# A four-layer transformer kernel: first loads of a layer issued by the layer before it, expert batches run from one plan, the cross layer's head in another order

## What was changed

Tiles X, XN, C and WRAW and some semaphores now outlive a layer. A layer issues the first loads of the next one near its own end (the latent layer: rows and raw expert weights; the expert layer: context, the first weight slices and rows of cross; the cross layer: rows of self), and the context layers no longer wait for their last store. The expert layer becomes a plan, unrolled: raw weights in two halves, weight turns in units of 512 columns, 5 banks, two X tiles, two picks and two XT pairs, with norm, turn, route and pick of the next batch between the units; the rank loop is replaced by a maximum with ties broken by position; rows are scaled by ScalarE, the bias matmul comes last in a unit. In the cross layer's head the first query projection, the fold, V and part of K stand elsewhere, and the adds of its last step go to VectorE.

```diff
+        if s == 0:
+            put(tail, s, 0, ("V", 0, 0), ("V", 0, 1), ("K", 1, 1), ("fold",))
+            put(tail, s, 1, ("V", 0, 2), ("V", 0, 3))
...
+    put(front, steps - 4, 0, ("ahead",))
...
-    plan = [("load", 0), ("wload", 0), ("wload", 1)] + norm_items(latent, 0, KT) + [("wsplit", 0), ("wsplit", 1)]
-    if not latent:
-        plan += [("wload", 2), ("wload", 3)]
-    plan += [turn(0, "x", ch) for ch in range(2)] + [turn(0, "c", ch, g) for g in range(KT // 4) for ch in range(2)]
+    first = norm_items(latent, 0, KT)
+    turns = [turn(0, "x", ch) for ch in range(2)], [turn(0, "c", ch, g) for g in range(KT // 4) for ch in range(2)]
     if latent:
+        plan = [("load", 0), ("wload", 0), ("wload", 1)] + first + [("wsplit", 0), ("wsplit", 1)] + turns[0] + turns[1]
         plan += [("q", 0)] + [("kv", 0, t) for t in range(2)] + [("kT", 0, 0), ("kv", 0, 2), ("kv", 0, 3)]
     else:
-        plan += [("wsplit", 2), ("wsplit", 3)]
-        plan += [("q", 0), ("K", 0, 0), ("K", 0, 1)]
-        plan += [("max", 0, qt, i, h) for i in range(KT // 4) for qt in range(QT) for h in range(2)]
-        plan += [("fold",), ("shift", 0), ("K", 1, 0), ("K", 1, 1), ("q", 1)] + [("V", 0, t) for t in range(KT // 2)]
+        at = first.index(("newton", 0, "x", 0))
+        plan = [("constants",)] + first[:at] + [("wsplit", 0), ("wsplit", 1), ("wload", 2), ("wload", 3)] + turns[1][:2]
+        plan += first[at:] + turns[1][2:] + [("K", 0, 0), ("K", 0, 1)] + turns[0] + [("q", 0), ("wsplit", 2), ("wsplit", 3)]
+        maxima = [("max", 0, qt, i, h) for i in range(KT // 4) for qt in range(QT) for h in range(2)]
+        plan += maxima[:6] + [("K", 1, 0)] + maxima[6:12] + [("q", 1)] + maxima[12:] + [("shift", 0)]
...
+    lone = None if latent else B * NP - 1
...
+                elif kind == "ahead":
+                    sp.wait_ge(full, last_turn[B - 1] + 1)
+                    sp.wait_ge(x_stored, 16)
+                    links.ahead(sp)
...
-            sp.wait_ge(x_stored, 16 * B)
...
-                elif kind == "add" and item[2] in BY_POOL[1:]:
+                elif kind == "add" and item[1] != lone and item[2] in BY_POOL[1:]:
...
+                elif kind == "add" and item[1] == lone and item[2]:
+
+                    _, s, t = item
+                    g = tile_no(s, t)
+                    dve.wait_ge(p_ready, g + 1)
+                    if t == 1:
+                        dve.wait_ge(full, unit["sum", s - 1] + 1)
+                    else:
+                        dve.wait_ge(dve_added, t - 1)
+                    first = probs[(g - 1) % PROBS] if t == 1 else acc_pool
+                    nc.vector.tensor_tensor(acc_pool[:, :, :], first[:, :, :], probs[g % PROBS][:, :, :], ALU.add)\
+                      .then_inc(dve_added, 1)
...
-    plan = [("load", 0), ("wload",), ("gload",)] + norm_items(False, 0, KT)
+    plan = [("wload",), ("gload",)] + norm_items(False, 0, KT)
...
+def expert_plan(B):
+
+    UNITS = QT * ROUTED // 2
+    plan = [("constants",), ("xload", 0), ("stats", 0), ("wturn", 0), ("wturn", 1), ("wturn", 2), ("bias",), ("newton", 0), ("rows", 0)]
+    plan += [("wturn", u) for u in range(3, ROUTED)]
+    plan += [("turn", 0, ch) for ch in range(2)] + [("ahead", "weights"), ("load", 1), ("xload", 1), ("route", 0), ("pick", 0)]
+    for b in range(B):
+        for k in range(UNITS):
+            plan.append(("unit", b, k))
+            more = b + 1 < B
+            if k == 0 and b and more:
+                plan += [("xload", b + 1)]
+            if k == 1 and more:
+                plan += [("stats", b + 1)]
+            if k == 3 and more:
+                plan += [("newton", b + 1), ("rows", b + 1)]
+            if k in (6, 7) and more:
+                plan += [("turn", b + 1, k - 6)]
+            if k == 7 and more:
+                plan += [("load", b + 2) if b + 2 < B else ("ahead", "rows")]
+            if k == 10 and more:
+                plan += [("route", b + 1)]
+            if k == 12 and more:
+                plan += [("pick", b + 1)]
+        plan += [("store", b)]
+    return plan
...
+        X = [links.X if (B - 1 - b) % 2 == 0 else None for b in range(B)]
+        other = sb("X", [P, QT, D])
+        X = [tile or other for tile in X]
...
+                elif kind == "store":
+                    b = item[1]
+                    for k in range(QT * PAIRS - BANKS, QT * PAIRS):
+                        sp.wait_ge(*freed(("unit", b, k)))
+                    if b:
+                        sp.wait_ge(x_stored, 16 * b)
+                    sp.dma_start(x_out[b * NQ:(b + 1) * NQ, :].rearrange("(t p) d -> p t d", p=P), X[b][:, :, :])\
+                      .then_inc(x_stored, 16)
+                elif kind == "ahead" and item[1] == "weights":
+                    sp.wait_ge(w_full, E)
+                    weights_ahead(sp)
+                elif kind == "ahead":
+                    sp.wait_ge(turn_full, 2 * B)
+                    sp.wait_ge(x_stored, 16)
+                    links.ahead(sp)
...
+                elif kind == "bias":
+                    act.wait_ge(bias_loaded, 32)
+                    act.wait_ge(bias_cleared, 1)
+                    nc.scalar.activation(bias[0:1, :], bias_raw[0:1, :], ACT.Copy).then_inc(bias_high_made, 1)
+                    nc.scalar.activation(bias_high[32:33, :], bias_raw[32:33, :], ACT.Copy).then_inc(bias_high_made, 1)
+                elif kind == "rows":
+                    b = item[1]
+                    act.wait_ge(norm_steps, NORM_STEPS * (b + 1))
+                    for t in range(QT):
+                        last = nc.scalar.activation(XN[:, t, :], XN[:, t, :], ACT.Identity, scale=newton[3][:, t:t + 1],
+                                                    bias=shifts[:, t:t + 1])
+                    last.then_inc(rows_ready, 1)
...
+                elif kind == "pick":
+                    b = item[1]
+                    wide = [P, QT, E]
+                    dve.wait_ge(route_full, b + 1)
+                    dve.wait_ge(const_made, 1 + E)
+                    chosen(b, 1, nc.vector.tensor_tensor(logits[:, :, :], routed[:, :, :],
+                                                         router_b[:, :].unsqueeze(1).broadcast_to(wide), ALU.add))
+                    chosen(b, 2, nc.vector.reduce_max(top[:, :], logits[:, :, :], AX.X))
+                    if b:
+                        dve.wait_ge(exp_done, b)
+                    chosen(b, 3, nc.vector.tensor_tensor(less[:, :, :], logits[:, :, :], top[:, :].unsqueeze(2).broadcast_to(wide),
+                                                         ALU.subtract))
+                    chosen(b, 4, nc.vector.tensor_tensor(best[:, :, :], logits[:, :, :], top[:, :].unsqueeze(2).broadcast_to(wide),
+                                                         ALU.is_ge))
+
+                    chosen(b, 5, nc.vector.tensor_tensor(place[:, :, :], best[:, :, :],
+                                                         order[:, :].unsqueeze(1).broadcast_to(wide), ALU.mult))
+                    chosen(b, 6, nc.vector.reduce_max(first[:, :], place[:, :, :], AX.X))
+                    chosen(b, 7, nc.vector.tensor_tensor(best[:, :, :], place[:, :, :], first[:, :].unsqueeze(2).broadcast_to(wide),
+                                                         ALU.is_ge))
+                    dve.wait_ge(exp_done, b + 1)
+                    chosen(b, 8, nc.vector.reduce_sum(total[:, :], less[:, :, :], AX.X))
+                    chosen(b, 9, nc.vector.reciprocal(weight[:, :], total[:, :]))
+                    chosen(b, 10, nc.vector.tensor_tensor(pick[b % 2][:, :, :], best[:, :, :],
+                                                          weight[:, :].unsqueeze(2).broadcast_to(wide), ALU.mult))
...
+                if kind == "wturn":
+                    ch, pair = item[1] % 2, item[1] // 2
+                    if unit[item] == 0:
+                        pe.wait_ge(raw_loaded, 32)
+                    for i in range(2):
+                        for c in range(2):
+                            half, e = divmod(2 * pair + i, E // 2)
+                            last = nc.tensor.transpose(bank[:, (2 * i + c) * P:(2 * i + c + 1) * P],
+                                                       raw[half][:, 2 * e + c, ch * P:(ch + 1) * P], ident[:, :])
+                    last.then_inc(w_full, 1)
...
+                elif kind == "unit":
+                    _, b, k = item
+                    t, pair = divmod(k, PAIRS)
+                    ts, es = slice(t * P, (t + 1) * P), slice(pair * 512, pair * 512 + 512)
+                    if k == 0:
+                        pe.wait_ge(turn_done, 2 * b + 2)
+                    if (b, t) == (0, 0):
+                        for ch in range(2):
+                            pe.wait_ge(*freed(("wturn", 2 * pair + ch)))
                     for i, (a, w, ch) in enumerate([(a, w, ch) for ch in range(2) for a, w in ((0, 0), (0, 1), (1, 0))]):
```

(135 more changed lines are left out.)

342 lines of the change are left out of this document (159 added, 183 removed).

## The program it belongs to

```python
def layer_norm(x, g, b): ...                       # L0_xattn: with gains and biases
def L0_xattn(latents, context, ...):               # 16 heads of 64, keys 1024, rope on k
    q = (layer_norm(latents) @ Wq); kv = layer_norm(context) @ Wkv
    attn = softmax(clip(q @ rope(k).T * scale, -11.0, 11.0)); return (attn @ v) @ Wo + bo
def L0_ffn(x, router_w, router_b, expert_w, expert_b):        # B, S, D, E = 4, 512, 256, 8
    logits = jnp.einsum('bsd,ed->bse', x, router_w) + router_b
    probs = jax.nn.softmax(logits, axis=-1)
    weights = jnp.max(probs, axis=-1)
    top1 = jnp.argmax(probs, axis=-1)
    y_all = jnp.einsum('bsd,eod->bseo', x, expert_w) + expert_b
    y = jnp.take_along_axis(y_all, top1[:, :, None, None], axis=2)[:, :, 0, :]
    return y * weights[:, :, None]
def L1_xattn(query, value, key, ...):              # 16 heads of 64, 1024 keys, biases on q, k, v
    return softmax((q / 8) @ k.T) @ v @ Wo + bo
def L1_ffn(x, Wq, Wk, Ws, Wd, Wv, Wo):             # 8 heads of 64, 512 keys, 2 of 5 experts for v and out
    ...
x = x + L0_xattn(_layernorm(x), ctx_1024, ...)
x = x + L0_ffn(_layernorm(x), ...)
x = x + L1_xattn(_layernorm(x), ctx_1024, ctx_1024, ...)
x = x + L1_ffn(_layernorm(x), ...)
```

## The kernel as it stood

| | |
|---|---|
| median of 3 runs | 2548.39 us (2547.73 to 2549.93) |
| profiled execution, its own time | 2544.89 us |
| span of the trace | 2542.9 us |
| TensorE matmul busy | 2332.5 us (92%) |
| VectorE busy | 1694.5 us (67%) |
| ScalarE busy | 1180.1 us (46%) |
| GpSimd busy | 934.1 us (37%) |
| latent layer's last store issued | 876.45 us |
| expert layer's last store issued | 1046.60 us |
| cross layer's last store issued | 2054.59 us |

### Its profile

One profiled execution on the slowest core, in us unless ns is written; L12 is line 12 of the kernel. 1 busy time (PEld: TensorE's weight loads), 2 busy tenths in 40 slices (PEclk: granted clock), 3 DMA queues, 4 the chain that ended last, 5 costly groups with the idle time before them and its releaser, 6 DMA issues. The chain is left out here.

```text
span 2542.9 us, 35559 instructions
## 1 busy us (share of the span) xinstructions
PE 2332.5 (92%) x13184; PEld 1499.3 (59%) x13184; DVE 1694.5 (67%) x2966; ACT 1180.1 (46%) x1886; POOL 934.1 (37%) x533
## 2 busy tenths in 40 slices
PE   4999999999999679799999999999999758889897
PEld 3556655665656467565556556655655445556565
DVE  4998798799798477645544554455355237878784
ACT  4566457456555210145553554455354413544454
POOL 3522222222122000157665775676567720101010
PEclk9999999999999879799999999999999977888887
DMA  3000000000000111400000000000000020000000
GB/s 112 19 1 26 17 1 13 31 1 1 11 7 1 43 49 33 130 13 1 1 26 17 1 1 26 17 1 1 3 16 1 1 61 9 1 1 26 17 1 25
DMA packets 62630, 48.59 MB, mean 19 GB/s; under 512 B 12226, under 2 KB 61954, under 8 KB 62466
## 3 DMA queue, kind: packets, MB, share of 16 engines
q1 hardware_dynamic: 62468, 46.40, 6.0%
HBM read 38.01 MB, written 8.39 MB: 18 GB/s over the span
## 5 line engine op out<-in xcount | busy, mean ns | idle before, releaser
L441 POOL TENSOR_TENSOR cross_acc_pool<-cross_acc_pool,cross_probs 128x1024 f32<-128x1024 f32 x192 | 457.7, 2384 | 44.3 <-ACT cross_probs L542 23.3
L661 DVE TENSOR_REDUCE cross_part<-cross_ring 128x1 f32<-128x512 f32 x512 | 323.8, 684 | 139.9 <-PE cross_ring L800 139.8
L427 POOL TENSOR_TENSOR latent_KR<-latent_rot 128x256 f32<-128x256 f32 x128 | 172.7, 1349 | 563.1 <-DVE latent_rot L655 563.1
L542 ACT ACTIVATE cross_probs<-cross_scores 128x1024 f32<-128x1024 f32 x256 | 250.0, 1025 | 100.7 <-PE cross_scores L833 97.0
L542 ACT ACTIVATE latent_probs<-latent_scores 128x1024 f32<-128x1024 f32 x256 | 247.1, 1017 | 74.9 <-PE latent_scores L829 74.9
L689 DVE TENSOR_TENSOR latent_acc_dve<-latent_acc_dve,latent_probs 128x1024 f32<-128x1024 f32 x192 | 258.8, 1348 | 10.4 <-DVE latent_acc_dve L689 0.5
L849 PE MATMUL latent_outT<-latent_probs,latent_VN 128*64 128x512 f32 x1024 | 247.9, 605 | 4.0 <-DVE latent_probs L676 3.9
L849 PE MATMUL cross_outT<-cross_probs,cross_VN 128*64 128x512 f32 x1024 | 247.8, 605 | 0.0
L676 DVE TENSOR_SCALAR latent_probs<-latent_probs 128x2048 f32<-128x2048 f32 x128 | 157.8, 1233 | 25.3 <-ACT latent_probs L542 25.3
L1137 POOL TENSOR_TENSOR self_acc_pool<-self_probs 128x1024 f32<-128x1024 f32 x16 | 39.3, 2458 | 349.6 <-ACT self_probs L1199 349.6
L441 POOL TENSOR_TENSOR cross_acc_pool<-cross_probs 128x1024 f32<-128x1024 f32 x32 | 77.0, 2407 | 227.6 <-PE cross_ring L861 200.2
(11 more groups left out here) (296 smaller groups left out, 5534.8 us busy)
## 6 DMA issues: line engine op xcount, KB each, us to landing
latent_C<-in_ctx_dram SPq DMA_DIRECT2D x4, 1024.0 KB, 6.5
cross_C<-in_ctx_dram SPq DMA_DIRECT2D x4, 1024.0 KB, 7.0
latent_XN<-in_x_dram SPq DMA_DIRECT2D x4, 512.0 KB, 3.9
latent_WRAW<-in_L_xattn_Wkv_dram SPq DMA_DIRECT2D x16, 128.0 KB, 2.5
latent_X<-in_x_dram SPq DMA_DIRECT2D x4, 512.0 KB, 3.8
x_after<-latent_X SPq DMA_DIRECT2D x4, 512.0 KB, 2.9
experts_raw<-in_L_ffn_expert_w_dram SPq DMA_DIRECT2D x1, 2048.0 KB
experts_XN<-x_after SPq DMA_DIRECT2D x4, 512.0 KB, 4.0
```

The costliest lines, as they stand in the source:

```text
L427: nc.gpsimd.tensor_tensor(KR[:, 2 * t:2 * t + 2, :], rot1s[n % 2][:, :, :], rot2s[n % 2][:, :, :], ALU.add)\
L441: nc.gpsimd.tensor_tensor(acc_pool[:, :, :], first[:, :, :], probs[g % PROBS][:, :, :], ALU.add)\
L542: nc.scalar.activation(probs[g % PROBS][:, :, :], scores[g % 2][:, :, :], ACT.Exp, scale=SCALE)\
L661: nc.vector.reduce_max(part[:, qt, h, i:i + 1], bank[:, :], AX.X).then_inc(taken, 1)
```

## Timing with the edit

The kernel now needs 1.7% less time.

The changed kernel took 2504.32 us, the median of 4 runs (2503.54 to 2505.09), beside 2548.73 us before (2547.73 to 2549.93): a ratio of 0.9831, 95% interval 0.9819 to 0.9843, or 44.4 us less. The profiled executions differ by less, 2544.89 against 2505.09 us, because the profiled one of before was 3.8 us under its median and the profiled one of after 0.8 us over its own.

The account below looks back on a forecast made before the run. Long steady stretches where TensorE has no gaps stay; gains come at three layers' heads and the expert batches. 15 + 17 + 9 + 5 + 5 = 51 us saved, so 2497 us, range 2480 to 2514.

Parts of the forecast that it names:

- Experts' head: Latent layer's store to first logits: weights and rows fetched ahead, plan interleaving turn and norm; 39.3 us to 24, about 15 saved.
- Experts' batches: First logits to expert store: norm, turn, route and pick fall under TensorE; 32.7 us a batch to 28.5, 17 us saved.
- the way to the other side: In-order plan makes TensorE wait at turns, moved work stalls cross's step 0: 55 us back, 2553 us; slower 0.03.
- Cross's head: Experts' store to cross's first exponentials: rows ahead and earlier block end bring maxima 9 us forward; moved work nets 4 us.
- Net 4 us: Cross: work taken from between maxima and scores mostly comes back in step 0, where TensorE is full; 4 us net gain.
- Cross's last adds: Adds of cross's last step, moved to VectorE: 1 us saved.
- Self's head: Store to self's first projection, 16.5 us: weights still fetched after the store, so only about 5 us saved.

## Afterwards

### Why the prediction held, and which of its steps did not

The forecast was 2497 us, 2480 to 2514; 2504.3 us were measured. The direction and the largest places were right. That the total came so close is in part luck: two mis-sized terms of the cross layer, of opposite sign, cancelled by half. Its head missed by 15.8 us, its last adds gave 8.2 us more than expected; the expert layer's head gave 4 us more and its batches 8 us less.

**The main cause** is the expert layer, 170.2 us from store to store before and 142.0 after, 28.2 of the 39.6 us between the traces. Fetching its rows and weights near the end of the latent layer is the largest single part: with these loads put back to the block's start, the kernel took 2516.2 us and so lost 11.8 us of its 44.4. Interleaving the next batch's turn (the transposes of its rows), route (the narrow matmuls of the router) and pick (the choice of the expert) with the 16 units of matmuls of the batch at hand is the second: put behind the last unit, 9.4 us were lost. Outside the expert layer, the last adds of cross on VectorE are worth 9.4 us (measured by giving them back to GpSimd), and the new order of cross's head took about 9 us away (2495.4 us with the old order). These four make 21.6 us. The rest, the earlier end of the blocks (they no longer wait for the last store), the loads ahead for cross and self and the rest of the new expert plan among it, was not undone by itself.

**Experts' head**, from the latent layer's last store to the first logits (VectorE's sum of the router's scores and its bias), 39.3 us expected to become 24: it became 20.3. The mechanism was right; the term was 4 us too small.

**Experts' batches**, expected at 28.5 us each, 17 us in all: from the first logits to the last store the four took 30.4 us each, a gain of 9.2. From logits to logits a batch takes 31.0 us, of which TensorE is idle 0.1; the 112 wide matmuls (512 columns) at 0.227 us are 25.4, and 5.6 are left for turn and route. The prediction counted 24.9 (its row of 45 matmuls in 10 us counts one that had begun earlier) and about 4, which make 28.9 and not 28.5. At full clock the 4 was right; what it left out is the clock. Behind the 24 narrow routing matmuls the granted clock fell to the lower of its two levels: five wide matmuls still started 0.23 to 0.33 us apart, the next eight about 0.43 instead of 0.23, 1.6 us a batch. With the narrow matmuls spread over four units the clock stayed at 1.00, a batch took 29.4 us and the kernel 2499.6 us. The trace of before had such a stretch already: 0.53 in 950 to 953 us, right behind its narrow matmuls. The Trainium skill, "TensorE: Matmul & The Clock Gate", Part 1, gives the engine's clock as either 1.2 or 2.4 GHz; the 0.43 and 0.23 us agree, nearly two to one.

That the short pick would fall under TensorE's work was right, but the prediction did not say that it must be short. With the old rank loop in the same place the kernel took 2522.0 us: VectorE, 71% busy, was late with the next norm, and TensorE waited for it at its own turn. This is the way to the other side that the prediction named, waits at each turn for norm and rows, at 17.6 us instead of its 55, and only with the long pick. (55 us on top of 2497 would have been 2552 us, not 2553.)

**Cross's head**, expected 9 us earlier at the maxima and 4 us net from the reordering: here the step failed. The first maximum came 3.5 us earlier (25.3 to 21.8 us behind the store), and the projections put between the maxima did not hide there but stretched them from 9.7 to 16.5 us. The first exponentials did come 8.9 us earlier (52.0 to 43.2), but from there to cross's first store it took 11.6 us more (264.1 to 275.8): the work moved to step 0 came back in full, and TensorE has no gaps there (10.00 of 10 us busy in each of the three windows from 1060 to 1090). The first store of cross came 2.8 us later than before; with the old order and the loads ahead, 5.3 us earlier. "Net 4 us" should have been about minus 8, and the 9 about 5.

**Cross's last adds**, expected at 1 us: they gave 9.2 in the trace and 9.4 when undone. GpSimd needs 2.4 us for an add, VectorE 1.3, and in the last step nothing stands behind which the slower engine could catch up. The wait stood in the trace of before, 7.8 us of TensorE ahead of the last sum, and the prediction's 1 us was worked out from no row.

**Self's head**, expected at 5 us: the first projection came 4.6 us sooner behind the store (16.5 to 11.8), and 3.6 us were left at the end, or about 6 by the six other traces with the same self layer.

### What to carry to other kernels

At a layer change, ask for each load whether anything hides it; in the expert layer nothing did, and issuing its loads in the layer before gave 11.8 us. For cross and self it gave less. In a plan that every engine walks in order, a long item on an engine that is far from full can still stop the others, through the next item of its queue: what is interleaved must be short. Before work is moved out of a head, look whether its new place has gaps; here it had none, and the move cost 8.1 us. A slow engine's lag that steps to come can hide is paid once at the end, and stands there in the trace as a wait.

### What the runs showed of the hardware

TensorE's granted clock fell without a gap in its work: it was busy in every window from 944 to 959 us, and yet 24 matmuls of 8 columns, 0.11 us apart, were followed by a stretch at 0.62. Four groups of six among wide matmuls left it at 1.00 over the whole batch, though the same 0.1 us of idle time stands in both.

In cross's new head two tiny VectorE operations took 0.93 us each while GpSimd ran its subtractions on the weights; with the old order, where no GpSimd operation runs beside them, the same ones took 0.16 and 0.17:

```profile
1020.92 3.88 POOL L397 TENSOR_TENSOR cross_WL<-WRAW,cross_WH 128x384 fp32r<-128x384 f32 x4
...
1022.92 0.93 DVE L600 TENSOR_TENSOR cross_newton<-cross_newton,cross_varr 128x4 f32<-128x4 f32 x1
...
1023.88 0.93 DVE L602 TENSOR_SCALAR cross_newton<-cross_newton 128x4 f32<-128x4 f32 x1
```

Each of the two ended within 0.03 us of the end of a GpSimd operation that ran beside it. The expert layer's head has a third such row, without a change of order: a 128x4 TENSOR_SCALAR took 0.64 us beside a GpSimd memset and ended with it, at 878.3 us; with the expert loads issued late it came when the memset was over, and took 0.17. That GpSimd causes it was not tried by itself. The Trainium skill, "GPSIMD Engine Reference", section 1, says that GpSimd shares its SBUF interfaces with VectorE, with contention for VectorE instructions that have two SBUF inputs or run in a 2-port performance mode. The first of the two rows has two SBUF inputs and agrees; the mode of the second, with one, is in no row here.
